# A recurrent block with an FP4 feed-forward: three-term down products, and three moves in the order of a step

## The chip, the cores and the metric

The kernel runs on one core of a Trainium2 chip. The metric is the device time of one execution in microseconds (us); the time of a version is the median of its runs.

## What is computed

The input x is 4 x 1024 x 256. It is normalised over its 256 channels, and two branches are added to it:

```python
x = x + attn(layernorm(x)) + ffn(layernorm(x))

# attn: RWKV-6. Five mixes of the token and the one before it (low-rank "LoRA" products),
# projections k, v, r, g, a decay w, a scan over time in 4 heads of 64, group norm, gate, Wo
S = exp(-exp(w_t)) * S + k_t^T v_t          # y_t = r_t (S + u k_t^T v_t)

# ffn: both operands of each product are rounded to FP4 in blocks of 16
h = silu(q(x) @ q(w_gate).T) * (q(x) @ q(w_up).T)      # 704 hidden channels
ffn = q(h) @ q(w_down).T
```

## The kernel before, in words

Time is cut into 8 steps of 128 tokens, each for the 4 batch rows at once. The whole kernel is written by hand: each engine (PE, ACT, DVE, POOL, SP) has its own list of instructions in a fixed order, and semaphores join them. A step has two parts on each engine, `front(step)` and `levels(step)`, and the end has a `finish`. The loop over steps 2 to 6 runs on the chip; steps 0, 1 and 7 are written out.

The front of a step finishes the recurrence of the step before (`recurrence`), makes the LoRA products, the five mixes and the projections of its own step, and in between does the second half of the feed-forward of the step before. The levels build the scan inside the 128 tokens as seven levels of small products, 1 token to 64 tokens apart: each level's products on PE (`level`, line 384) are followed by a decay on DVE (`rescale`, line 1095) and a masked copy (`keep_level`, line 1124); between them stands the first half of the step's own feed-forward.

The feed-forward goes by batch row b = 0 to 3. For a row, `gate_up` makes two half rows (u = 2b and 2b + 1), each 12 products of 352 columns in the type fp32r: operands are split into a high and a low part, and each product is made in three terms, high x high, high x low and low x high. ACT and DVE form the hidden row, DVE scales it by blocks (`ffn_scale`) and rounds it (`ffn_round`), POOL multiplies the scales back (`scale_hidden`), PE transposes the row into the PSUM tile `ft` (`hidden_transposes`, line 366), ACT copies it to SBUF (`hidden`, line 762), PE multiplies it with the down weights in fp32 (`down`, line 377; six products of 256 columns, each recorded as two), and DVE adds the result to the output (`add_down`, line 1077). `hidden_transposes(b)` waits for `add_down(b - 1)` (semaphore `s_fo`), since both use `ft`.

In the front, PE's order around the change is: recurrence, transposes of row 0, `gate_up` 4, `down` 0, the state products (line 490), LoRA products (lines 497, 500), `gate_up` 5, transposes of row 1, first mixes (line 328), `down` 1, decay products (line 530), mix of v, projection of k (line 339), decay (line 543), transposes of y and of row 2, `gate_up` 6, `down` 2, mix of r, projection of v (line 563), output projection (line 447), mix of g, `gate_up` 7, projections of r and g, transposes of the rounded input (`head_transposes_q`, line 311). In the levels: level 0, the bonus products (line 611), level 1, transposes of row 3, `gate_up` 0, level 2, `down` 3, level 3, and so on.

DVE's order in the front: `y_bonus`, `shift_mix`, product 4, `add_down` 0, `y_stats`, `add_state`, `head_sums`, product 5, streams of the decay and k mixes (`stream`, line 1032), `add_down` 1, scale row 2, stream v, round row 2, `head_norm`, `head_stats`, `decay_tree`, `gated`, `add_down` 2, product 6, stream r, `head_round`, `add_attention`, stream g, product 7, scale row 3, `products`, round row 3. In the levels: rescale 0, bonus, `input_low` (line 1120), rescale 1, and then the levels' copies between products of the feed-forward, to the scaling and rounding of rows 0 and 1.

POOL adds the input to each mix behind its stream (`add_x_decay`, `add_x`, lines 1344 to 1354). `ACT` makes five tanh of the LoRA products (lines 811 to 815).

Of the kernel before, what the change touches and what calls it, by code (L numbers as in the profile page):

```python
# [26 lines left out]
P = 128  # L27
# [87 lines left out]
def build(nc, x, vecs, w_lora, b_lora, td_a, td_b, w_proj, w_gu, w_dn, ident, masks, head_ones, out):  # L115
    with ExitStack() as ctx:
# [20 lines left out]
        wdn = sb("wdn", [P, KT, C])  # L137
# [49 lines left out]
        hxt = in_raw(KT * P).rearrange("p (t c) -> p t c", c=P)  # L187
# [20 lines left out]
        s_k, s_v, s_r, s_g, s_ktok, s_z0 = sem("s_k"), sem("s_v"), sem("s_r"), sem("s_g"), sem("s_ktok"), sem("s_z0")  # L208
# [4 lines left out]
        s_xql, s_wlo, s_sdec = sem("s_xql"), sem("s_wlo"), sem("s_sdec")  # L213
# [87 lines left out]
        def _(pe):  # L301
# [118 lines left out]
            def weight_transposes(g):  # L420

                pieces, tiles = weight_groups[g]
                pe.wait_ge(s_wsc, pieces)
                if 2 <= g < GU_GROUPS:
                    pe.wait_ge(s_wev, g - 1)
                    pe.wait_ge(s_wlo, g - 1)
                if g > GU_GROUPS:
                    pe.wait_ge(s_wev, g)
                to = ft if g % 2 or g >= GU_GROUPS else gu
# [42 lines left out]
            def front(step, tail=True):  # L472
# [80 lines left out]
                pe.wait_ge(s_dec, through(step))  # L553
# [28 lines left out]
                head_transposes_q(step)  # L582
# [19 lines left out]
            def levels(step, more=True, tail=True):  # L602

                level(step, 0)

                if tail:
                    pe.wait_ge(s_hxt, through(step - 1, 4) - 1)
                for hb in range(HBS):
                    c0 = 2 * (hb // B)
                    for t in (slice(0, HS), slice(HS, L)):  # L610
                        mm = pe.matmul(ft[t, hb * HS:(hb + 1) * HS], rk[:, hb, t], consts[:, c0:c0 + HS], start=True, stop=True)
                mm.then_inc(s_bonmm, 1)
                level(step, 1)
# [12 lines left out]
                if not tail:  # L626
                    weight_transposes(GU_GROUPS + 1)
                gate_up(step, 2)
                level(step, 5)
                gate(step, 3)  # L630
                level(step, 6)
                up(3)
                if not tail:
                    pe.wait_ge(s_wev, len(weight_groups))

# [15 lines left out]
        def _(act):  # L651
# [68 lines left out]
            def weight_copy(g):  # L720

                _, tiles = weight_groups[g]
                act.wait_ge(s_wt, g + 1)
                src, n = (ft if g % 2 or g >= GU_GROUPS else gu), len(tiles) // 2
                if g < GU_GROUPS:
                    act.copy(wgu_hi[:, :, 4 * g * P:(4 * g + n) * P].rearrange("p h (j c) -> p j h c", c=P),
                             src[:, 0:2 * n * P].rearrange("p (j h c) -> p j h c", h=HALVES, c=P)).then_inc(s_wev, 1)
                elif tiles[-1][1] == P:
                    act.mul(wdn[:, 0:n, :], src[:, 0:n * C].rearrange("p (t c) -> p t c", c=C), 1.0 / 6.0).then_inc(s_wev, 1)
                else:  # L730
                    act.mul(wdn[:, KT - n:KT - 1, :], src[:, 0:(n - 1) * C].rearrange("p (t c) -> p t c", c=C), 1.0 / 6.0).then_inc(act_own, act_did.one())
                    act.mul(wdn[0:REST, KT - 1, :], src[0:REST, (n - 1) * C:n * C], 1.0 / 6.0).then_inc(s_wev, 1)
# [29 lines left out]
            def hidden(step, b):  # L762
# [5 lines left out]
                act.copy(hxt[:, 0:KT - 1, :], ft[:, 0:(KT - 1) * P].rearrange("p (t n) -> p t n", n=P)).then_inc(act_own, act_did.one())  # L768
                act.copy(hxt[0:REST, KT - 1, :], ft[0:REST, (KT - 1) * P:KT * P]).then_inc(s_hxt, 1)  # L769
# [16 lines left out]
            def front(step, tail=True):  # L786
                prev = step - 1
                if tail:
# [15 lines left out]
                    silu(prev, 4)  # L804
                if not tail:
                    weight_abs(1)
                    weight_abs(2)
                act.wait_ge(s_lora, through(step))
# [4 lines left out]
                act.activation(lh[0:HS, 2], pair[0][HS:P, 0:N], ACT.Tanh).then_inc(act_own, act_did.one())  # L813
                act.activation(lh[0:HS, 1, 0:N // 2], pair[0][0:HS, N:N + N // 2], ACT.Tanh).then_inc(act_own, act_did.one())
                act.activation(lh[0:HS, 1, N // 2:N], pair[0][HS:P, N:N + N // 2], ACT.Tanh).then_inc(s_lh, 1)
                if tail:
                    silu(prev, 5)
                    hidden(prev, 1)
# [19 lines left out]
                for h in range(HALVES):  # L838
                    act.activation(ee[:, h, :].rearrange("p (t n) -> p t n", t=2), pair[1][:].rearrange("p (t h n) -> p h t n", t=2, h=HALVES)[:, h], ACT.Exp,
                                   bias=vec[:, TD_MIU + h:TD_MIU + h + 1]).then_inc(act_own, act_did.one())  # L840
                if tail:
                    hidden(prev, 2)
                act.wait_ge(act_own, act_did.total())
# [96 lines left out]
        def _(v):  # L940
# [56 lines left out]

            def head_sums(step):
# [22 lines left out]
            def shift_mix(step):  # L1021
                v.wait_ge(s_dx, through(step))
                if later(step):
                    v.wait_ge(s_lora, before(step))
# [169 lines left out]
            def first_front(step):  # L1194
# [30 lines left out]
            def front(step):  # L1225
# [5 lines left out]
                y_stats(prev)  # L1231
                add_state(prev)
# [25 lines left out]
            def finish(step):  # L1258
# [4 lines left out]
                ffn_product(step, 5)  # L1263
                ffn_scale(step, 2)
# [4 lines left out]
                ffn_scale(step, 3)  # L1269
                ffn_round(step, 3)  # L1270
                gated(step)
                add_down(step, 2)
                add_attention(step)
                add_down(step, 3)

            def levels(step, tail=True):
# [5 lines left out]
                keep_level(step, 0)  # L1282
                keep_level(step, 1)
# [3 lines left out]
                if tail:  # L1287
                    add_down(step - 1, 3)
                rescale(step, 3)
# [5 lines left out]
                rescale(step, 4)  # L1295
                row_scales(step, 0)
# [6 lines left out]
                ffn_scale(step, 1)  # L1303
                ffn_round(step, 1)
# [186 lines left out]
```

## Time and profile before

| | us |
|---|---|
| median of 3 runs | 670.21 (668.93 to 670.26) |
| profiled execution, its own time | 672.22 |
| its span, first to last instruction | 670.4 |
| PE busy (matmuls) | 620.8 |
| DVE busy | 559.5 |
| ACT busy | 315.1 |
| POOL busy | 270.9 |

The mean granted clock of TensorE was 0.985 of full speed. Busy time is the time in which an engine worked on at least one instruction; PE's matmuls overlap, so that the distance from one start to the next is what one costs, and the duration of a record is longer. In the timeline a row is a run of like instructions of one engine: the start, the duration from the first start to the last end, the line, what is written from what, and how many records; in brackets how long the engine had stood idle before it and whom it waited for.

### The profile page before, as it was taken

To read this page: it belongs to the slowest core of one execution; us is meant where nothing else is said; L and a number is where in the kernel's file an instruction comes from. 1 tells how busy PE (TensorE), PEld (TensorE's weight loads), DVE (VectorE), ACT (ScalarE), POOL (GpSimd) and SP (SyncE) were. 2 spreads that over 40 slices of the span, in tenths; PEclk is the share of its full clock that TensorE was granted. 3 is DMA by queue.
4 is the path that set the end of the run, shared out by engine and by line. 5 is a ranking of instruction groups with operands and counts; after the bars stand their busy time and mean duration, and the time that the engine had idled before them with its cause. 6 is when DMAs were issued, how large, how long until landed. Compare 5 with 4: busy or idle time off the path is not lost.

```text
span 670.4 us, 16571 instructions
## 1 busy us (share of the span) xinstructions
PE 620.8 (93%) x7034; PEld 458.9 (68%) x7034; DVE 559.5 (83%) x919; ACT 315.1 (47%) x578; POOL 270.9 (40%) x160
## 2 busy tenths in 40 slices
PE   1576999999999999999999999999999999999987
PEld 0233687668857787668857688667867688677975
DVE  5799688988889778987889779987889788887793
ACT  3233275632737355542827346542737236542621
POOL 3355035641275215741274314750365313840151
PEclk9998899999999999999999999999999999999998
DMA  8100000010000200020000100010000000000000
GB/s 286 65 0 0 3 3 1 0 56 11 3 1 0 57 11 2 1 55 12 2 0 1 57 11 1 1 55 12 3 0 1 25 12 1 1 23 3 11 0 31
DMA packets 13689, 13.75 MB, mean 21 GB/s; under 512 B 1648, under 2 KB 13360, under 8 KB 13616
## 3 DMA queue, kind: packets, MB, share of 16 engines
q1 hardware_dynamic: 12784, 12.42, 5.8%
q8 instruction: 55, 0.90, 0.6%
q10 hardware_dynamic: 832, 0.27, 0.2%
q14 instruction: 18, 0.15, 0.1%
HBM read 8.50 MB, written 4.19 MB: 19 GB/s over the span
## 4 chain that ended last, share of the span: by engine, by line
PE 76%; DVE 9%; POOL 7%; issue 5%; ACT 1%; DMA 1%; POOLq 0%; DVEq 0%; ACTq 0%
PE gu L348 16%; PE pair L339 12%; PE ft L381 9%; PE pair L417 7%; PE pair L447 4%; PE pair L563 4%; PE pair L328 4%; PE ft L374 3%; POOL xx L1354 3%; PE pair L497 3%; PE pair L459 2%; PE pair L468 2%; DVE rk_all L1105 2%; DVE xx L1039 2%; PE pair L308 1%
## 5 line engine op out<-in xcount | busy, mean ns | idle before, releaser
L1360 POOL TENSOR_TENSOR raw<-hv,hsc 128x704 f32<-128x704 f32 x32 | 45.4, 1418 | 145.5 <-DVE hv L958 145.5
L381 PE MATMUL ft<-wdn,raw 128*128 128x256 f32 (+1 forms) x384 | 95.9, 391 | 1.5 <-ACT raw L769 0.9
L339 PE MATMUL pair<-xx,wproj 128*128 128x512 f32 x192 | 90.6, 623 | 7.0 <-POOL xx L1354 7.0
L1354 POOL TENSOR_TENSOR xx<-xx,xnt 128x1024 f32<-128x1024 f32 x32 | 78.1, 2441 | 40.6 <-DVE xx L1039 40.6
L348 PE MATMUL gu<-wgu_hi,xqt_hi 128*128 128x352 f32 x256 | 89.6, 350 | 1.8 <-DVE hv L1054 1.7
L381 PEld LDWEIGHTS ft<-wdn,raw 128*128 128x128 f32 (+1 forms) x384 | 68.5, 189 | 25.1 <-issue 10.6
L348 PE MATMUL gu<-wgu_hi,xqt_lo 128*128 128x352 f32 x256 | 82.6, 323 | 0.0
L348 PE MATMUL gu<-wgu_lo,xqt_hi 128*128 128x352 f32 x256 | 82.5, 322 | 0.0
L1105 DVE TENSOR_TENSOR rk_all<-rk_all,dt 128x1024 f32<-128x1024 f32 x48 | 58.9, 1227 | 26.4 <-PE pair L417 26.1
L339 PEld LDWEIGHTS pair<-xx,wproj 128*128 128x128 f32 x192 | 37.1, 199 | 55.6 <-issue 48.1
L742 ACT ACTIVATE sg<-gu 128x352 f32<-128x352 f32 x64 | 29.7, 465 | 87.0 <-PE gu L348 85.5
L1039 DVE SCALAR_TENSOR_TENSOR xx<-pair,vec,dxt 128x512 f32<-128x512 f32 x80 | 55.3, 741 | 5.0 <-PE pair L328 5.0
L417 PEld LDWEIGHTS pair<-rk_all 64*64 64x64 f32 x3072 | 49.3, 134 | 14.1 <-issue 9.3
L417 PE MATMUL pair<-rk_all 64*64 64x32 f32 x3072 | 54.5, 220 | 3.7 <-DVE rk_all L1105 3.4
L348 PEld LDWEIGHTS gu<-wgu_hi,xqt_hi 128*128 128x128 f32 x256 | 48.0, 188 | 12.3 <-issue 8.6
L1423 POOL TENSOR_TENSOR raw<-vv,bon 128x1024 f32<-128x1024 f32 x8 | 15.2, 1904 | 97.4 <-DVE rk_all L1105 97.4
L1054 DVE TENSOR_TENSOR hv<-gu,sg 128x352 f32<-128x352 f32 x64 | 33.1, 518 | 18.9 <-ACT sg L742 12.6
L348 PEld LDWEIGHTS gu<-wgu_lo,xqt_hi 128*128 128x128 f32 x256 | 48.2, 188 | 0.0
L348 PEld LDWEIGHTS gu<-wgu_hi,xqt_lo 128*128 128x128 f32 x256 | 48.1, 188 | 0.0
L956 DVE SCALAR_TENSOR_TENSOR hv<-hmg,hv 128x704 f32<-128x704 bf16 x32 | 37.1, 1160 | 7.8 <-ACT hmg L750 7.7
L328 PE MATMUL pair<-lh,wblora 32*128 32x512 f32 x160 | 36.8, 657 | 5.4 <-ACT vv L861 2.0
L1370 POOL TENSOR_TENSOR gns<-gns,expo 128x16 f32<-128x16 f32 x8 | 23.3, 2911 | 42.0 <-DVE gns L988 42.0
(152 smaller groups left out, 1261.0 us busy)
## 6 DMA issues: line engine op xcount, KB each, us to landing
xl<-in_x SPq DMA_DIRECT2D x8, 512.0 KB, 4.5
out<-raw SPq DMA_DIRECT2D x8, 384.0 KB, 5.0
wproj<-in_w_proj SPq DMA_DIRECT2D x1, 1280.0 KB, 6.5
out<-raw SPq DMA_DIRECT2D x8, 128.0 KB, 1.7
raw<-in_w_gu SPq DMA_DIRECT2D x1, 768.0 KB, 5.9
raw<-in_w_dn SPq DMA_DIRECT2D x1, 704.0 KB, 6.5
raw<-in_w_gu SPq DMA_DIRECT2D x1, 640.0 KB, 7.6
wblora<-in_b_lora SPq DMA_DIRECT2D x10, 32.0 KB, 5.5
```

Of the source, the lines that this page charges most:

```text
L328: return pe.matmul(to[:, h * N:(h + 1) * N], wblora[rows, t, h * P:(h + 1) * P], lh[rows, t, :], start=True, stop=True)
L339: mm = pe.matmul(to[:, h * N:(h + 1) * N], wproj[:, w, k, h * P:(h + 1) * P], xx[:, f, k, :], start=(k == 0), stop=(k == HALVES - 1))
L348: mm = pe.matmul(gu[:, part * 512:part * 512 + HI], xs[:, k, b * L:(b + 1) * L], ws[:, k, c0:c0 + HI], start=(n == 0), stop=(n == len(term ...
L381: mm = pe.matmul(dn, hxt[0:w, t, :], wdn[0:w, t, :], start=(t == 0), stop=(t == KT - 1))
L417: mm = pe.matmul(to[half, c0:c0 + HS // 2].rearrange("p (n m) -> p n m", m=m), kk[rows, hb, half], odd, start=True, stop=True)
L742: act.activation(sg[:, u % 2, :], gu[:, 0:HI], ACT.Silu).then_inc(s_sg, 1)
L956: v.scalar_tensor_tensor(blocks, binade, FLAT, blocks, ALU.max, ALU.add).then_inc(dve_own, dve_did.one())
L1039: ins = v.scalar_tensor_tensor(xx[:, f, h, :], src[:, h * N:(h + 1) * N], lam, dxt[:, h, :], ALU.add, ALU.mult)
L1054: v.tensor_tensor(hidden_blocks(u), blocked(gu[:, 512:512 + HI]), blocked(sg[:, u % 2, :]), ALU.mult).then_inc(s_hm, 1)
L1105: v.tensor_tensor(odd_even, odd_even, bcast(over, m), ALU.mult).then_inc(s_up, 1)
L1354: pool.tensor_tensor(x3, x3, xnt0, ALU.add).then_inc(s_xx, 1)
L1360: pool.tensor_tensor(blocked(hx[:, b % 2, :]), row_blocks(b), bcast(hsc[:, b % 2, 0, :], BLOCK), ALU.mult).then_inc(s_hx, 1)
```

## The change

The down product is made in three one-pass terms of type fp32r, as the gate and up products are already. For this the down weights and the transposed hidden row are kept as a high and a low part. The high part of a row is ACT's copy as before; the low part is new on DVE (`hidden_low`: PSUM minus the high part, two instructions), as are the low parts of the weights (`weight_low_down`, once each for two groups of weights in step 0). `down` waits for the low part. The low part of row 0 stands on DVE between the scaling and the rounding of row 1, row 1's between `y_stats` and `add_state`, row 2's between `head_stats` and `decay_tree`, and row 3's between the copies of levels 0 and 1.

Moves: row 1's transposes stand ahead of the LoRA products on PE, and ACT's copy of them ahead of the five tanh; the LoRA products signal ACT in two parts; the mix of r waits for the first exponential of the decay and not for the second; the transposes of the rounded input stand behind level 0; the bonus products have 16 columns and not 64; in step 0 `shift_mix` stands ahead of a weight rounding.

```diff
-        wdn = sb("wdn", [P, KT, C])
+        wdn_hi = sb("wdn_hi", [P, KT, C], F32R)
+        wdn_lo = sb("wdn_lo", [P, KT, C], F32R)
+        hxt_hi = sb("hxt_hi", [P, KT, P], F32R)
+        hxt_lo = sb("hxt_lo", [P, KT, P], F32R)
...
             def down(step, b):
-                pe.wait_ge(s_hxt, before(step, 4) + b + 1)
-                for t in range(KT):
+                pe.wait_ge(s_hlo, before(step, 4) + b + 1)
+                terms = [(hs, ws, t) for t in range(KT) for hs, ws in ((hxt_hi, wdn_hi), (hxt_hi, wdn_lo), (hxt_lo, wdn_hi))]
+                for n, (hs, ws, t) in enumerate(terms):
                     w = P if t < KT - 1 else REST
-                    mm = pe.matmul(dn, hxt[0:w, t, :], wdn[0:w, t, :], start=(t == 0), stop=(t == KT - 1))
+                    mm = pe.matmul(dn, hs[0:w, t, :], ws[0:w, t, :], start=(n == 0), stop=(n == len(terms) - 1))
                 mm.then_inc(s_dn, 1)
...
                 if tail:
+                    hidden_transposes(prev, 1)
                     pe.wait_ge(s_y, through(prev))
                 pe.wait_ge(s_xm, through(step))
                 for k in range(HALVES):
-                    pe.matmul(pair[0][:, 0:N], walora[:, k, 0:P], xmt[:, k, :], start=(k == 0), stop=(k == HALVES - 1))
+                    mm = pe.matmul(pair[0][:, 0:N], walora[:, k, 0:P], xmt[:, k, :], start=(k == 0), stop=(k == HALVES - 1))
+                mm.then_inc(s_lora, 1)
...
                 if tail:
                     gate_up(prev, 5)
-                    hidden_transposes(prev, 1)
...
-                pe.wait_ge(s_dec, through(step))
+                pe.wait_ge(s_ee, through(step, 2))
                 mix(R_MIX, pair[1])
...
                 project(pair[0], 3, G_MIX).then_inc(s_gmm, 1)
-                head_transposes_q(step)
...
                 level(step, 0)
+                head_transposes_q(step)
...
-                        mm = pe.matmul(ft[t, hb * HS:(hb + 1) * HS], rk[:, hb, t], consts[:, c0:c0 + HS], start=True, stop=True)
+                        mm = pe.matmul(ft[t, hb * HS:hb * HS + BLOCK], rk[:, hb, t], consts[:, c0:c0 + BLOCK], start=True, stop=True)
...
+            def hidden_low(step, b):
+                v.wait_ge(s_hxt, before(step, 4) + b + 1)
+                if b or later(step):
+                    v.wait_ge(s_dn, before(step, 4) + b)
+                v.tensor_tensor(hxt_lo[:, 0:KT - 1, :], ft[:, 0:(KT - 1) * P].rearrange("p (t n) -> p t n", n=P),
+                                hxt_hi[:, 0:KT - 1, :].bitcast(F32), ALU.subtract).then_inc(dve_own, dve_did.one())
+                v.tensor_tensor(hxt_lo[0:REST, KT - 1, :], ft[0:REST, (KT - 1) * P:KT * P], hxt_hi[0:REST, KT - 1, :].bitcast(F32),
+                                ALU.subtract).then_inc(s_hlo, 1)
...
                 weight_round(0)
-                weight_round(1)
                 v.wait_ge(s_early, 16 * EARLY_LOADS)
                 shift_mix(step)
+                weight_round(1)
...
                 y_stats(prev)
+                hidden_low(prev, 1)
                 add_state(prev)
...
                     head_stats(step + 1)
+                hidden_low(prev, 2)
                 decay_tree(step)
...
                 keep_level(step, 0)
+                if tail:
+                    hidden_low(step - 1, 3)
                 keep_level(step, 1)
...
                 ffn_scale(step, 1)
+                hidden_low(step, 0)
                 ffn_round(step, 1)
```

## Rows read from the trace of the kernel before

**Rows 1.** The page, the chain that ended last, by engine.

```profile
PE 76%; DVE 9%; POOL 7%; issue 5%; ACT 1%; DMA 1%; POOLq 0%; DVEq 0%; ACTq 0%
```

**Rows 2.** Stretches, a steady step: busy us of PE, PEld, DVE, ACT, POOL; granted clock; DMA.

```profile
324.60:401.20 76.60, 75.64 (x883) 56.54 (x884) 65.48 (x110) 38.82 (x74) 32.17 (x18) 1.00 0.05 16
```

**Rows 3.** Timeline of PE in that step: start, us, what, records.

```profile
333.06 2.95 PE L381 MATMUL ft<-wdn,raw 128*128 128x256 f32 x12
...
337.02 1.98 PE L497 MATMUL pair<-xmt,walora 128*128 128x512 f32 x4
...
341.99 0.82 PE L374 MATMUL ft<-consts,raw 128*128 128x128 f32 x6
342.76 1.14 PE L328 MATMUL pair<-lh,wblora 32*128 32x512 f32 x8
...
349.38 3.67 PE L339 MATMUL pair<-xx,wproj 128*128 128x512 f32 x8 [0.27 <-POOL xx L1354]
...
357.67 2.95 PE L381 MATMUL ft<-wdn,raw 128*128 128x256 f32 x12
...
365.16 3.62 PE L447 MATMUL pair<-wproj,xmt 128*128 128x256 f32 x16
...
390.04 1.14 PE L417 MATMUL pair<-rk_all 64*64 64x32 f32 x64
```

**Rows 4.** Timeline of PE, two neighbouring one-pass products of `gate_up` 4.

```profile
332.74 0.32 PE L348 MATMUL gu<-wgu_lo,xqt_hi 128*128 128x352 f32 x1
332.90 0.33 PE L348 MATMUL gu<-wgu_hi,xqt_lo 128*128 128x352 f32 x1
```

**Rows 5.** Instruction groups of DVE by shape: busy us, mean ns, idle before.

```profile
L1122 DVE TENSOR_TENSOR xqt_lo<-gu,xqt_hi 128x1024 fp32r<-128x1024 f32 x8 | 9.7, 1214 | 0.0
...
L995 DVE TENSOR_TENSOR wgu_lo<-gu,wgu_hi 128x768 fp32r<-128x768 f32 x1 | 1.0, 952 | 0.0
```

**Rows 6.** Timeline of DVE in the same step.

```profile
328.37 0.89 DVE L952 SCALAR_TENSOR_TENSOR hv<-hv,hsc 128x704 f32<-128x704 f32 x1
330.12 1.64 DVE L956 SCALAR_TENSOR_TENSOR hv<-hmg,hv 128x704 f32<-128x704 bf16 x1 [0.86 <-ACT hmg L750]
...
332.60 1.22 DVE L1150 TENSOR_TENSOR yy<-pair,raw 128x1024 f32<-128x1024 f32 x1
...
336.05 0.42 DVE L1082 TENSOR_TENSOR xl<-ft,xl 128x256 f32<-128x256 f32 x1 [0.24 <-PE ft L381]
...
343.23 0.53 DVE L1054 TENSOR_TENSOR hv<-gu,sg 128x352 f32<-128x352 f32 x1 [0.87 <-ACT sg L742]
343.96 2.72 DVE L1039 SCALAR_TENSOR_TENSOR xx<-pair,vec,dxt 128x512 f32<-128x512 f32 x4 [0.20 <-PE pair L328]
...
358.92 2.37 DVE L1089 TENSOR_TENSOR dt<-dt 128x512 f32<-128x512 f32 x7
...
383.38 1.23 DVE L1105 TENSOR_TENSOR rk_all<-rk_all,dt 128x1024 f32<-128x1024 f32 x1
...
387.56 1.20 DVE L1105 TENSOR_TENSOR rk_all<-rk_all,dt 128x1024 f32<-128x1024 f32 x1
```

**Rows 7.** Timeline of ACT and of POOL in the same step.

```profile
331.05 0.26 ACT L769 COPY raw<-ft 64x128 f32<-64x128 f32 x1
...
329.00 2.01 POOL L1342 TENSOR_TENSOR dxt<-xnt 128x1024 f32<-128x1024 f32 x1 [0.50 <-ACT xnt L660]
```

**Rows 8.** Timeline of PE, the bonus products of the same step.

```profile
380.69 1.15 PE L611 MATMUL ft<-consts,ee 128*64 128x64 f32 x32
```

**Rows 9.** Timeline of DVE in step 0, the first stream.

```profile
32.62 2.73 DVE L1039 SCALAR_TENSOR_TENSOR xx<-pair,vec,dxt 128x512 f32<-128x512 f32 x4 [3.58 <-PE pair L328]
```

**Rows 10.** The finish: timeline of PE, then one stretch (columns as in rows 2).

```profile
659.06 1.48 PE L374 MATMUL ft<-consts,raw 128*128 128x128 f32 x6 [2.13 <-POOL raw L1360]
660.33 4.74 PE L447 MATMUL pair<-wproj,xmt 128*128 128x256 f32 x16
...
660.00:661.00 1.00, 1.00 (x5) 0.87 (x4) 0.00 (x0) 0.42 (x1) 0.00 (x0) 0.50 0.00 0
```

More of the change, by code:

```diff
@@ L767, in hidden @@
                     act.wait_ge(s_dn, before(step, 4))
-                act.copy(hxt[:, 0:KT - 1, :], ft[:, 0:(KT - 1) * P].rearrange("p (t n) -> p t n", n=P)).then_inc(act_own, act_did.one())
-                act.copy(hxt[0:REST, KT - 1, :], ft[0:REST, (KT - 1) * P:KT * P]).then_inc(s_hxt, 1)
+                act.copy(hxt_hi[:, 0:KT - 1, :], ft[:, 0:(KT - 1) * P].rearrange("p (t n) -> p t n", n=P)).then_inc(act_own, act_did.one())
+                act.copy(hxt_hi[0:REST, KT - 1, :], ft[0:REST, (KT - 1) * P:KT * P]).then_inc(s_hxt, 1)
             def both(ap):
@@ L804, in front @@
                     silu(prev, 4)
+                    hidden(prev, 1)
                 if not tail:
@@ L807, in front @@
                     weight_abs(2)
-                act.wait_ge(s_lora, through(step))
+                act.wait_ge(s_lora, before(step, 2) + 1)
                 if later(step):
@@ L813, in front @@
                 act.activation(lh[0:HS, 2], pair[0][HS:P, 0:N], ACT.Tanh).then_inc(act_own, act_did.one())
+                act.wait_ge(s_lora, through(step, 2))
                 act.activation(lh[0:HS, 1, 0:N // 2], pair[0][0:HS, N:N + N // 2], ACT.Tanh).then_inc(act_own, act_did.one())
@@ L817, in front @@
                     silu(prev, 5)
-                    hidden(prev, 1)
                 else:
@@ L839, in front @@
                     act.activation(ee[:, h, :].rearrange("p (t n) -> p t n", t=2), pair[1][:].rearrange("p (t h n) -> p h t n", t=2, h=HALVES)[:, h], ACT.Exp,
-                                   bias=vec[:, TD_MIU + h:TD_MIU + h + 1]).then_inc(act_own, act_did.one())
+                                   bias=vec[:, TD_MIU + h:TD_MIU + h + 1]).then_inc(s_ee, 1)
                 if tail:
                     hidden(prev, 2)
-                act.wait_ge(act_own, act_did.total())
+                act.wait_ge(s_ee, through(step, 2))
                 act.activation(dt[:, 0:HBS * L], ee[:].rearrange("p h n -> p (h n)"), ACT.Exp, scale=-1.0).then_inc(s_dec, 1)
@@ L996, in weight_low, with weight_low_down @@
                                 wgu_hi[at].rearrange("p h (j c) -> p j h c", c=P).bitcast(F32), ALU.subtract).then_inc(s_wlo, 1)
+            def weight_low_down(g):
+                v.wait_ge(s_wev, g + 1)
+                _, tiles = weight_groups[g]
+                n = len(tiles) // 2
+                whole = n if tiles[-1][1] == P else n - 1
+                at = slice(0, whole) if whole == n else slice(KT - n, KT - 1)
+                ins = v.scalar_tensor_tensor(wdn_lo[:, at, :], ft[:, 0:whole * C].rearrange("p (t c) -> p t c", c=C), 1.0 / 6.0,
+                                             wdn_hi[:, at, :].bitcast(F32), ALU.mult, ALU.subtract)
+                if whole < n:
+                    ins.then_inc(dve_own, dve_did.one())
+                    ins = v.scalar_tensor_tensor(wdn_lo[0:REST, KT - 1, :], ft[0:REST, whole * C:n * C], 1.0 / 6.0,
+                                                 wdn_hi[0:REST, KT - 1, :].bitcast(F32), ALU.mult, ALU.subtract)
+                ins.then_inc(s_wlo, 1)
+            def hidden_low(step, b):
[6 more added lines that the diff above has]
+                                ALU.subtract).then_inc(s_hlo, 1)
             def head_sums(step):
@@ L1023, in shift_mix @@
                 if later(step):
-                    v.wait_ge(s_lora, before(step))
+                    v.wait_ge(s_lora, before(step, 2))
                 for h in range(HALVES):
@@ L1263, in finish @@
                 ffn_product(step, 5)
+                hidden_low(step, 1)
                 ffn_scale(step, 2)
@@ L1269, in finish @@
                 ffn_scale(step, 3)
+                hidden_low(step, 2)
                 ffn_round(step, 3)
@@ L1272, in finish @@
                 add_down(step, 2)
+                hidden_low(step, 3)
                 add_attention(step)
@@ L1295, in levels @@
                 rescale(step, 4)
+                if not tail:
+                    weight_low_down(GU_GROUPS + 1)
                 row_scales(step, 0)
```

15 lines of the change are left out of this document (9 added, 6 removed).

## The prediction
> **What bounds the kernel now.** I read the chain of work that ended last, then one steady step in the stretches view, then that step engine by engine on the timeline. The chain is PE for three quarters of the span [rows 1]. In the step that begins at 324.6 us PE is busy for 75.6 of 76.6 us and DVE for 65.5 [rows 2]: PE has next to no gap, but DVE has only 11 us of room, and DVE works in a fixed order with waits of its own. So I ask of every edit two things: what PE saves, and whether DVE, which now has to deliver one more operand to each down product, is there in time. All times below are from that one step; seven steps are of this form; step 0 and the finish are costed apart.
>
> **What the down product costs and would cost.** A down product is 12 records (six fp32 products, two records each); the two in [rows 3] take 2.95 us each, of which about 2.9 is room on the engine. The new one is 18 one-pass products of 256 columns. The trace has one-pass products of 352 columns only; they start 0.16 us apart [rows 4]. Bounds: 0.16 as they are (18 x 0.16 = 2.9, nothing saved) and 0.16 x 256/352 = 0.116 (2.1). I take 0.12, so 2.2, because the distance goes with the columns where the weights are loaded alongside; saved 0.7 each, 22 us for the 32 of them if PE alone set the pace.
>
> **What the low part costs.** hidden_low is two DVE subtractions from PSUM, 640 columns and 128 columns. The same operation takes 1.214 us at 1024 columns and 0.952 at 768 [rows 5], 1.02 ns a column, so 0.82 and 0.30; with the overlap of 0.08 between neighbours that is some 0.95 us of DVE and 1.04 until PE may start. Four in a step are 3.8 us; DVE would be busy for 69.3 us of a step in which PE has 75.6 - 4 x 0.7 = 72.8 to do. That fits as a sum, so the places decide.
>
> **Row 0.** Before, DVE ends the second row's normalise at 329.26, waits 0.86 for ACT and starts the rounding at 330.12, whose first pass takes 1.64 [rows 6]. Now hidden_low(0) stands ahead of the rounding and needs ACT's copy of the transposed row, which ends at 331.31 [rows 7]. DVE stands for 2.1 us instead of 0.86, subtracts until 332.3, and rounds until 334.0 (two passes of 0.9, less the overlap) instead of 332.6, where the next work begins [rows 6]. I take the rounding's first pass without the stretch, because POOL's difference, beside which it took 1.64, ends at 331.01 [rows 7]. The Trainium skill, SBUF — State Buffer, "Who interferes with whom", says that a DVE instruction with two SBUF inputs waits for a GpSimd instruction that reads SBUF, and one with a single SBUF input does not. By that rule the low pass, which has one input in PSUM, stays at 0.95 beside POOL; if it stretched as the rounding did, each would be 0.75 longer and the sum some 5 us higher. Lateness behind it: 1.4 us.
>
> **Row 1 and LoRA.** add_down(0) could have started at 335.81 (it waited 0.24 for PE until 336.05 [rows 6]); now 337.25, ending at 337.67. Row 1's transposes, moved ahead of the LoRA products, need this add. PE: row 0's product and the state product fill 333.06 to 337.02 [rows 3], now until 336.3; then PE stands 1.4 us, transposes (0.77, [rows 3]) and starts LoRA at 338.4, 1.4 late. LoRA to the mixes took 342.76 - 337.02 = 5.74 us, now 4.97 without the transposes: mixes at 343.4, 0.6 late. The split LoRA semaphore lets ACT begin three of its five tanh about 1 us earlier; that just covers the transposes that no longer stand between, and gains nothing more. On ACT row 1's copy moves ahead of the tanh, into time in which ACT waits for LoRA: nothing; without that wait it would cost its 0.9. No DMA moves, and POOL's and SP's orders stay.
>
> **Mixes to project K.** DVE from the end of add_down(0) (336.4) to the first stream (343.96) has 6.5 us of work, 0.87 and 0.20 being waits [rows 6]. Now it starts at 337.6, with hidden_low(1) 0.95 more: stream at 345.0, 1.0 late. Project K waits for POOL behind that stream already (0.27 idle, [rows 3]), so it goes from 349.38 to about 350.2, and the 0.7 of row 1's product is not seen: PE waits for POOL instead.
>
> **Row 2: the price of the change.** hidden_low(2) stands behind head_norm and head_stats, which end where the decay tree starts, 358.92 [rows 6]. DVE is 0.5 to 0.9 late here (the wait at add_down(1) takes 0.4 of the 1.0, a stretch beside POOL gives some back), so 359.75; low part done at 360.8. PE reached this product at 357.67 [rows 3], now at 358.5, and stands for 2.3 us. The old one ended at 360.55 (357.67 + 2.9), the new one ends at 363.05: 2.5 us late. From there to the last projection PE runs through, so this stays. The mix of R no longer waits for the decay, only for its first exponentials: worth nothing, both were done before PE came.
>
> **Level 0 and row 3.** The query transposes (1.0 us) now stand behind level 0, so the first rescale comes about 1 us earlier in the chain. But the second rescale (383.38, [rows 6]) stands behind input_low, which needs those transposes and ACT's copy: only 0.2 of it remains, 2.3 late. The bonus products, 16 columns for 64, took 1.15 [rows 8]; bounds 0 (they are set by their weights: 64 level products of 32 columns take 1.14 [rows 3]) and 0.8; either way it is hidden behind input_low. hidden_low(3) adds 1.0 ahead of the third rescale, which ended at 388.76 and now ends at 392.1. Level 3 began at 390.04, set by row 3's product [rows 3]; now the rescale sets it: 392.15, 2.1 late. After that the order is unchanged: **2.1 us a step**, 14.7 for seven.
>
> **The ends.** In step 0 DVE shifts ahead of a weight rounding; it idled 3.58 us for the first mix [rows 9] and would get about 2.7 of it back, less 0.6 for the two low parts of the down weights, which stand among its levels (about 2 us of DVE at the rate of [rows 5], the rest of it in gaps where DVE waits for PE): -2.1. In the finish three low parts (2.9) stand in the chain to the last row's transposes, with 0.4 of waits for ACT: +3.3, less 0.7 for the last product: +2.6. With bounds of 0 and twice these terms the ends give between -1 and +6. Sum: -2.1 + 14.7 + 2.6 = **+15.2 us**. The profiled execution had a span of 670.4 and took 672.2; it lies 2.0 above the median of 670.2, so against the median the forecast is **685.4**.
>
> **Rivals.** *(a) The clock falls too.* At the finish PE stood for 2.13 us, and afterwards the granted clock was 0.50, 1.2 GHz [rows 10]; six transposes took 1.48 for 0.82 and 16 output products 4.74 for 3.62 [rows 3, 10], 1.8 us together. My stall at row 2 is as long. Price 7 x 1.8 = 12.6: 698. Against it: the rest of a step is denser than the finish, and a stall nearer 1.4 may not do it. The Trainium skill, TensorE: Matmul & The Clock Gate, "HAM oscillation", describes this for bursts of products between waits; by it the loss would come back in every step, which is what this rival counts. *(b) Faster.* DVE's sum fits (69.3 in 72.8). If the low part of row 2 is there when PE comes, at 358.5 by the walk, that is if DVE is over 2 us earlier than I have it, PE's saving is seen: all of it 670.2 - 22 = 648, half of it 659. It decides at one place, PE's start of row 2's product against the end of hidden_low(2). For it: much of DVE's time there is stretch beside POOL (the normalise of head_norm and the rounding), which can fall otherwise. *(c) The one-pass products start 0.16 apart*, so that the change of terms saves nothing. Only row 2's and the last product show it: 0.7 x 8 = 5.6, 691. *(d)* Row 0's and row 2's stalls and PE's saving cancel: 670.
>
> **Numbers.** Forecast 0.40, (a) 0.22, (c) 0.08, (b) 0.26, (d) 0.04. A measurement here tells about 0.2% (1.3 us) from nothing: slower 0.70, faster 0.26, same 0.04. The slower cases' own range is 678 to 699; for 8 in 10 I go down to 660, which leaves out the better half of (b) and the tail of (a).
>
> **What the next profile would show.** Right: records of the down product 0.12 apart; PE waiting for DVE's low part at row 2 for about 2 us and at row 1's transposes for the add for over 1; the low part at 0.8 and 0.3 us; DVE busy near 69 of a step of 78.5. Wrong: no wait at row 2's product and a step of 73 to 75 us (b), a granted clock under 1.00 in the middle of the kernel (a), products 0.16 apart (c).

## The result and the profile after

The changed kernel takes **689.13 us** (median of 4 runs, 688.52 to 692.12) where the kernel before, beside it, took 669.57 (665.96 to 670.26): a ratio of **1.032** with a 95% interval of 1.029 to 1.035. The profiled execution took 689.29 us with a span of 687.5 and a mean granted clock of 0.980. One correction to the text above: the steps 2 to 6 do not run as a loop on the chip; all eight steps are written out. No number of the prediction hangs on it.

A step is read from the first product of the recurrence, PE's product with the state (line 459 before, 463 after), to that of the next step. Before: 76.43 us for each of the seven. After: 83.51 for step 1, 78.69 on average for steps 2 to 6, 77.63 for the last. Step 1 starts at 91.00 instead of 95.35, and the finish, from the start of the last recurrence to the end, takes 41.9 instead of 40.08. So the span's 17.1 us are: -4.35 (step 0), +7.1 (step 1), 5 x 2.26, +1.2 (last step), +1.8 (finish).

The page after: the engines' busy time, and the chain that ended last, by engine; the chain answers to [rows 1].

```profile
PE 612.4 (89%) x7226; PEld 463.5 (67%) x7226; DVE 587.1 (85%) x986; ACT 316.4 (46%) x578; POOL 268.6 (39%) x160
...
PE 57%; DVE 33%; issue 6%; ACT 2%; POOL 1%; DMA 1%; DVEq 0%; ACTq 0%; POOLq 0%
```

PE has 8.4 us less to do (620.8 before) and DVE 27.6 more (559.5 before), and DVE's share of the chain went from 9% to 33%: PE now waits for DVE at several places. Two stretches, step 1 and a steady step (busy us of PE, PEld, DVE, ACT, POOL; granted clock; DMA); the second answers to [rows 2]:

```profile
91.00:174.50 83.50, 78.96 (x905) 59.89 (x904) 69.28 (x118) 39.05 (x73) 31.86 (x18) 0.94 0.05 14
...
331.90:410.60 78.70, 74.15 (x907) 56.77 (x906) 69.13 (x118) 38.86 (x73) 31.98 (x18) 1.00 0.05 15
```

In the steady step PE is busy for 1.5 us less than in [rows 2] and the step is 2.1 longer: PE stands still for 4.5 us where it stood for 1.0. Where it stands is in PE's timeline of that step, which answers to [rows 3, 8]:

```profile
340.33 0.28 PE L384 MATMUL ft<-wdn_hi,hxt_hi 128*128 128x256 f32 x1
340.44 0.28 PE L384 MATMUL ft<-wdn_lo,hxt_hi 128*128 128x256 f32 x1
...
341.98 0.28 PE L384 MATMUL ft<-wdn_hi,hxt_lo 128*128 128x256 f32 x1
342.19 0.38 PE L384 MATMUL ft<-wdn_hi,hxt_hi 64*128 64x256 f32 x1
342.42 0.28 PE L384 MATMUL ft<-wdn_lo,hxt_hi 64*128 64x256 f32 x1
...
344.94 0.84 PE L376 MATMUL ft<-consts,raw 128*128 128x128 f32 x6 [1.04 <-DVE xl L1113]
345.62 1.88 PE L502 MATMUL pair<-xmt,walora 128*128 128x512 f32 x4
350.56 1.14 PE L330 MATMUL pair<-lh,wblora 32*128 32x512 f32 x8
357.52 3.67 PE L341 MATMUL pair<-xx,wproj 128*128 128x512 f32 x8 [0.43 <-POOL xx L1397]
368.14 0.39 PE L384 MATMUL ft<-wdn_hi,hxt_hi 128*128 128x256 f32 x1 [2.17 <-DVE hxt_lo L1026]
390.97 1.11 PE L616 MATMUL ft<-consts,ee 128*64 128x16 f32 x32
399.56 1.13 PE L420 MATMUL pair<-rk_all 64*64 64x32 f32 x64
```

The one-pass products of 256 columns start 0.12 us apart. At the last, 64-row part of a row the distances are 0.21 and 0.23 before they are 0.12 again, so that the product takes 2.41 us (340.33 to the state product at 342.74) and not 2.2. At rows 1 and 2, where the first product too is followed by a gap, it takes 2.54 and 2.53. PE stands 1.04 us at row 1's transposes, for the add of row 0, and 2.17 at row 2's product, for its low part. DVE's timeline of the same step says why; it answers to [rows 6]:

```profile
338.61 0.82 DVE L1024 TENSOR_TENSOR hxt_lo<-ft,hxt_hi 128x640 fp32r<-128x640 f32 x1 [2.08 <-ACT hxt_hi L775]
339.35 0.27 DVE L1026 TENSOR_TENSOR hxt_lo<-ft,hxt_hi 64x128 fp32r<-64x128 f32 x1
339.55 0.87 DVE L963 SCALAR_TENSOR_TENSOR hv<-hmg,hv 128x704 f32<-128x704 bf16 x1
341.26 1.22 DVE L1181 TENSOR_TENSOR yy<-pair,raw 128x1024 f32<-128x1024 f32 x1
344.38 0.41 DVE L1113 TENSOR_TENSOR xl<-ft,xl 128x256 f32<-128x256 f32 x1
352.10 2.72 DVE L1070 SCALAR_TENSOR_TENSOR xx<-pair,vec,dxt 128x512 f32<-128x512 f32 x4
367.07 0.82 DVE L1024 TENSOR_TENSOR hxt_lo<-ft,hxt_hi 128x640 fp32r<-128x640 f32 x1
...
390.16 1.95 DVE L1136 TENSOR_TENSOR rk_all<-rk_all,dt 128x1024 f32<-128x1024 f32 x1 [0.60 <-PE pair L420]
393.36 1.23 DVE L1136 TENSOR_TENSOR rk_all<-rk_all,dt 128x1024 f32<-128x1024 f32 x1
```

DVE stands 2.08 us for ACT's copy ahead of row 0's low part (ACT ends it at 338.58; it answers to [rows 7]), then rounds row 1 and comes to row 0's add late. Row 2's transposes begin on PE at 363.23, but DVE comes to its low part only at 367.07. The same two places in the whole kernel, in the waits of PE (total, times, longest):

```profile
PE ft L384 <- DVE hxt_lo L1026: 17.0, 9, 2.2
...
PE ft L376 <- DVE xl L1113: 9.3, 9, 1.4
```

The last step bears this out by itself: it prepares no next step, so that `head_stats` (0.88 us in a steady step) does not stand ahead of row 2's low part, and PE's wait there is 1.28 us; the step is 1.06 shorter than the ones before it.

The low part's two groups on DVE (busy, mean ns of one, idle before), with 19.7 us of waiting for ACT in all:

```profile
L1024 DVE TENSOR_TENSOR hxt_lo<-ft,hxt_hi 128x640 fp32r<-128x640 f32 x32 | 26.6, 830 | 19.7 <-ACT hxt_hi L775 19.7
L1026 DVE TENSOR_TENSOR hxt_lo<-ft,hxt_hi 64x128 fp32r<-64x128 f32 x32 | 8.7, 272 | 0.0
```

Step 1 has the same stall of 2.17 us, but here the granted clock fell behind it, from 1.00 to 0.50. PE's timeline of step 1:

```profile
127.26 0.39 PE L384 MATMUL ft<-wdn_hi,hxt_hi 128*128 128x256 f32 x1 [2.17 <-DVE hxt_lo L1026]
127.48 0.28 PE L384 MATMUL ft<-wdn_lo,hxt_hi 128*128 128x256 f32 x1
127.60 0.28 PE L384 MATMUL ft<-wdn_hi,hxt_lo 128*128 128x256 f32 x1
...
128.55 0.41 PE L384 MATMUL ft<-wdn_hi,hxt_hi 128*128 128x256 f32 x1
128.77 0.41 PE L384 MATMUL ft<-wdn_lo,hxt_hi 128*128 128x256 f32 x1
```

And one stretch of it (columns as above):

```profile
131.00:137.00 6.00, 6.00 (x14) 3.69 (x15) 4.80 (x6) 0.65 (x2) 2.49 (x1) 0.50 0.01 3
```

From 128.5 on the products are 0.21 apart: 1.2 GHz for 2.4. Step 1 is 4.8 us longer than the steps after it (83.51 for 78.69). Below are, from the finish, the last transposes and the output products, which answer to [rows 10], and the first stream of step 0, which answers to [rows 9]:

```profile
678.29 0.84 PE L376 MATMUL ft<-consts,raw 128*128 128x128 f32 x6 [0.61 <-DVE xl L1113]
678.97 3.62 PE L451 MATMUL pair<-wproj,xmt 128*128 128x256 f32 x16
```

```profile
29.26 2.73 DVE L1070 SCALAR_TENSOR_TENSOR xx<-pair,vec,dxt 128x512 f32<-128x512 f32 x4 [0.46 <-PE pair L330]
```

### The profile page after: what moved, and what is told of

Its sections match the earlier page's. It is cut to its first block, busy times and chain, and to the rows that moved or that the text cites. A ratio compares the mean times of both kernels' runs of the same rounds, so it can differ in the third digit from the quotient of the medians.

```text
span 687.5 us, 17054 instructions
## 1 busy us (share of the span) xinstructions
PE 612.4 (89%) x7226; PEld 463.5 (67%) x7226; DVE 587.1 (85%) x986; ACT 316.4 (46%) x578; POOL 268.6 (39%) x160
## 4 chain that ended last, share of the span: by engine, by line
PE 57%; DVE 33%; issue 6%; ACT 2%; POOL 1%; DMA 1%; DVEq 0%; ACTq 0%; POOLq 0%
PE gu L350 12%; PE pair L341 8%; PE pair L420 7%; PE ft L384 7%; DVE xx L1070 5%; PE pair L568 4%; PE pair L451 4%; PE ft L376 3%; DVE rk_all L1136 3%; PE pair L330 3%; DVE xv L959 2%; DVE hv L963 2%; DVE hv L959 2%; PE pair L463 2%; DVE xmt L1057 2%
## 5 line engine op out<-in xcount | busy, mean ns | idle before, releaser
L341 PE MATMUL pair<-xx,wproj 128*128 128x512 f32 x192 | 90.4, 622 | 8.3 <-POOL xx L1397 8.3
L1136 DVE TENSOR_TENSOR rk_all<-rk_all,dt 128x1024 f32<-128x1024 f32 x48 | 63.8, 1330 | 15.3 <-PE pair L420 15.3
L384 PE MATMUL ft<-wdn_hi,hxt_hi 128*128 128x256 f32 x192 | 61.1, 318 | 17.0 <-DVE hxt_lo L1026 17.0
L384 PEld LDWEIGHTS ft<-wdn_hi,hxt_hi 128*128 128x128 f32 x192 | 37.1, 193 | 29.7 <-DVE hxt_lo L1026 19.6
L384 PE MATMUL ft<-wdn_lo,hxt_hi 128*128 128x256 f32 x192 | 55.0, 287 | 0.0
L384 PE MATMUL ft<-wdn_hi,hxt_lo 128*128 128x256 f32 x192 | 55.0, 287 | 0.0
L1466 POOL TENSOR_TENSOR raw<-vv,bon 128x1024 f32<-128x1024 f32 x8 | 15.2, 1903 | 92.0 <-DVE rk_all L1136 92.0
L774 ACT CAST hxt_hi<-ft 128x640 fp32r<-128x640 f32 x32 | 22.2, 693 | 53.9 <-PE ft L376 53.9
L1024 DVE TENSOR_TENSOR hxt_lo<-ft,hxt_hi 128x640 fp32r<-128x640 f32 x32 | 26.6, 830 | 19.7 <-ACT hxt_hi L775 19.7
```

What stands on the lines that cost most here:

```text
L341: mm = pe.matmul(to[:, h * N:(h + 1) * N], wproj[:, w, k, h * P:(h + 1) * P], xx[:, f, k, :], start=(k == 0), stop=(k == HALVES - 1))
L384: mm = pe.matmul(dn, hs[0:w, t, :], ws[0:w, t, :], start=(n == 0), stop=(n == len(terms) - 1))
L1136: v.tensor_tensor(odd_even, odd_even, bcast(over, m), ALU.mult).then_inc(s_up, 1)
```

## The experiments

Four theories were set against each other. Theory 1, mine: the *places* of the low parts in DVE's fixed order set the time. Theory 2: the one-pass products themselves are the slow part. Theory 3: the moves cost time. Theory 4: DVE's sum of work counts, wherever it stands. All experiments start from the changed kernel; a step is that of steps 2 to 6 unless another is named, and ratios are to the kernel before.

**no_low.** The third term takes the high part of the row again, and the low parts are gone; this leaves the low part of the hidden row out of the computation.

```diff
-    terms = [... for hs, ws in ((hxt_hi, wdn_hi), (hxt_hi, wdn_lo), (hxt_lo, wdn_hi))]
+    terms = [... for hs, ws in ((hxt_hi, wdn_hi), (hxt_hi, wdn_lo), (hxt_hi, wdn_hi))]
-    pe.wait_ge(s_hlo, ...)
+    pe.wait_ge(s_hxt, ...)
-    hidden_low(...)
```

> Leaves out the low part of the hidden row: the 18 products stay, the third term takes the high part again, hidden_low is gone and the product waits for ACT's copy. Theory 1 (DVE's place for the low parts sets the time): PE's saving shows where POOL does not hide it; no wait at row 2's product, a step of 74.9 us, about 653 us in all (648 to 658). Theory 2 (18 one-pass products with their own weight loads are what is slow): no change to the changed kernel, 685 to 690. Theory 3 (the moved transposes and the level order cost the time): still over the kernel before, 672 or more.

**moves_only.** The down product in fp32 as before, no low parts, all the moves.

```diff
-    terms = [... three terms ...]
+    terms = [(hxt_hi, wdn_hi, t) for t in range(KT)]
-    hidden_low(...), weight_low_down(...)
```

> The moves alone: down products in fp32 as before, no low parts. Theory 1: PE stays full, a step of 75.9 to 76.4 us, step 0 some 4 to 5 us shorter than before, 662 to 667 us in all. Theory 3: a step of 77 us or more and over 675 us.

Both came out as theory 1 had them. no_low took 655.66 us, ratio 0.980 (0.976 to 0.985); moves_only 664.61, ratio 0.993 (0.990 to 0.996). Their steady steps, in the stretches view, no_low first:

```profile
315.00:389.80 74.80, 73.81 (x906) 56.73 (x904) 66.41 (x110) 38.84 (x73) 32.14 (x18) 1.00 0.05 16
```

```profile
319.00:395.20 76.20, 75.44 (x883) 56.19 (x883) 66.36 (x110) 38.90 (x73) 32.15 (x18) 1.00 0.06 16
```

The spans take the change apart: 670.4 before, 663.8 with the moves (-6.6), 653.8 with the one-pass terms (-10.0), 687.5 with the low parts (**+33.7**). The execution that was profiled before took 672.22, above its median; by the medians the three are -5.1 (from 669.73), -9.0 and +33.5. Theories 2 and 3 fall: each of the two parts alone gains. In a step the moves take 0.25 us off, the three-term product 1.35 (76.18 to 74.83), and the low parts add 3.86; the rest of the first gain lies in step 0, and 4.8 of the 33.7 in the clock of step 1. The four low parts are 4 x 0.95 = 3.8 us of DVE, so in this order they cost about as much time as they are work, though by the sums PE and DVE would have room for them. moves_only is faster than both kernels, than the one before by 0.7%.

**low2_early.** Row 2's low part one place earlier, ahead of seven small instructions.

```diff
+    hidden_low(prev, 2)
     if step + 1 < CHUNKS:
         head_stats(step + 1)
-    hidden_low(prev, 2)
```

> One exchange in DVE's order: the low part of row 2 ahead of head_stats (0.87 us). Theory 1: PE's wait at row 2's product falls from 2.17 to about 1.3 us and a step from 78.7 to 77.8; 682 to 684 us in all. Theories 2 and 3: no change, 687 to 690.

680.96 us, ratio 1.017 (1.013 to 1.022); the step is 77.79, 0.90 shorter, and PE's wait at row 2's product went from 2.17 to 1.27 in a steady step. The wait is shorter by what no longer stands ahead of the low part on DVE (0.88 us). The sum of DVE's work is unchanged, so theory 4 in its plain form falls here. Step 1 is 77.80 too: in the profiled execution no clock fell behind the shorter stall.

**sums_in_wait.** The head's sums and statistics of the step after the next, some 2.5 us of DVE, go into the wait of 2.08 us ahead of row 0's low part.

```diff
-    head_sums(step + 1)
     ffn_product(prev, 5)
...
-    head_stats(step + 1)
     hidden_low(prev, 2)
...
     ffn_scale(step, 1)
+    head_sums(step + 2)
+    head_stats(step + 2)
     hidden_low(step, 0)
```

> head_sums and head_stats of the next step (2.3 us of DVE) move from the front into the time in which DVE waits for row 0's copy (2.08 us), ahead of hidden_low(0); no work is added or taken away. Theory 1: DVE comes to hidden_low(2) some 1.8 us earlier, the wait at row 2's product falls under 0.5 us, a step of 76.9 us, 675 to 678 us in all. Theories 2 and 3: no change, 687 to 690.

A miss. 685.62 us (679.59 to 686.45), ratio 1.023 (1.017 to 1.029); the profiled execution is the fastest of the four, and the step in it is 78.05 where 76.9 was expected. In it the clock fell in no step; the other three ran at a mean clock of 0.977 to 0.982 for its 0.990, and no trace shows where it fell in them. PE's wait at row 2's product is 1.27 us, no shorter than in low2_early, and the one at row 1's transposes grew from 1.04 to 1.46. DVE's timeline, behind the second low part:

```profile
343.25 0.52 DVE L1080 TENSOR_TENSOR hv<-gu,sg 128x352 f32<-128x352 f32 x1 [0.54 <-ACT sg L743]
344.28 2.72 DVE L1065 SCALAR_TENSOR_TENSOR xx<-pair,vec,dxt 128x512 f32<-128x512 f32 x4 [0.51 <-PE pair L325]
```

The time that DVE gained in the front became two waits, for ACT and for the first mixes on PE, of 1.05 us together; and the moved work is 0.4 longer than the wait that was to hold it, so row 0's low part came later still. Time freed on DVE is worth something only up to the next place at which it waits anyway.

**ybonus_early.** One instruction of 1.22 us goes into that wait instead.

```diff
     ffn_scale(step, 1)
+    y_bonus(step)
     hidden_low(step, 0)
...
-    y_bonus(prev)
     shift_mix(step)
     ffn_product(prev, 4)
     add_down(prev, 0)
...
-    y_bonus(step)
     ffn_product(step, 4)
     y_stats(step)
```

> y_bonus (1.14 us of DVE) moves ahead of hidden_low(0), into the wait for row 0's copy; nothing else. Theory 1 (the chain row 0's copy, low part, rounding, add of row 0, row 1's transposes, LoRA): the 1.04 us for which PE waits at row 1's transposes are gone, a step falls from 78.7 to 77.8 us, the wait at row 2's product stays near 2; 681 to 684 us in all. Theory 4 (the sum of DVE's work is what counts, not its place): no change, 687 to 690.

Mostly a miss: 688.93 us, ratio 1.026 (1.020 to 1.032), step 78.47, only 0.22 shorter where 0.9 was expected. The group of `shift_mix` on DVE:

```profile
L1057 DVE SCALAR_TENSOR_TENSOR xmt<-dxt,vec,xnt 128x512 f32<-128x512 f32 x16 | 20.2, 1307 | 2.7 <-POOL dxt L1384 2.7
```

Its two instructions take 2.55 us in a steady step where they took 1.63 in the changed kernel. Now that `y_bonus` no longer stands between, both run beside POOL's scaling of row 1, where only the first did for 0.42 us; on both engines the instructions read two operands from SBUF. Of the 1.14 us that the move takes off DVE the stretch eats 0.92, and 0.22 is left. Whether that is the cause was tested by two further kernels.

**ybonus_early_shift.** `shift_mix` stands ahead of the rounding of row 1, while POOL idles.

```diff
     y_bonus(step)
     hidden_low(step, 0)
+    shift_mix(step + 1)
     ffn_round(step, 1)
...
-    shift_mix(step)
     ffn_product(prev, 4)
```

> ybonus_early with shift_mix moved from the start of the front into the gap between hidden_low(0) and the rounding of row 1, where POOL stands idle. In ybonus_early DVE had 1.14 us less to do ahead of row 1's add, but shift_mix ran beside POOL's scale_hidden(1) and took 2.55 instead of 1.63, so that only 0.2 was left and the step shortened by 0.22 (78.69 to 78.47). Theory 1 (DVE's order, from the rounding of row 1 to the first stream, sets this part): shift_mix takes 1.63 again, y_stats starts 0.9 earlier, step 77.6. Rival (the chain rounding, POOL's scaling, row 1's transposes, LoRA sets it): the rounding now ends 1.6 later, POOL's scaling ends at 12.4 us of the step, the transposes come only 0.3 earlier, step 78.2. If the stretch had nothing to do with the neighbour on POOL, shift_mix stays at 2.5 and the step is over 78.4.

**ybonus_early_add.** The front begins with `ffn_product(prev, 4)` and `add_down(prev, 0)`, and `shift_mix(step)` follows.

> ybonus_early with product 4 and add_down(0) ahead of shift_mix. DVE then stands about 1.0 us for the end of row 0's down product, the add ends 1.0 earlier, shift_mix runs behind POOL's scale_hidden(1) and takes 1.6 to 1.9. Theory 1 (DVE's order up to the first stream sets the time): y_stats starts 0.1 to 0.4 later, step 78.5 to 78.9. Rival (the add, row 1's transposes and LoRA set it): LoRA 0.6 earlier, step 77.9.

The group of `shift_mix` in the first:

```profile
L1052 DVE SCALAR_TENSOR_TENSOR xmt<-dxt,vec,xnt 128x512 f32<-128x512 f32 x16 | 12.2, 799 | 2.7 <-POOL dxt L1380 2.7
```

The first has steps of 77.63 as theory 1 said (but 80.8, 79.15 and 79.09 for steps 1, 3 and 5; the two last at a mean clock of 0.98), and 682.62 us, ratio 1.019 (1.015 to 1.023). The second took 683.76 us (a single run); in it `shift_mix` is short as well (809 ns), DVE waits for row 0's product, and its steps are 78.47 to 78.50 (79.98 for step 1, where the clock fell), the same as in ybonus_early. PE's wait at row 1's transposes, 0.82 us in ybonus_early, is gone there and the step is no shorter: the earlier add is worth nothing by itself. So it is DVE's order from the rounding to the first stream that sets this part, and the stretch was the cause of the miss.

**down2_late.** PE makes row 2's product behind the mix of r and the projection of v, and DVE adds it later.

```diff
     gate_up(prev, 6)
-    down(prev, 2)
     ... mix of r, projection of v ...
+    down(prev, 2)
     output_projection(prev)
...
     head_round(step)
+    add_down(prev, 2)
     add_attention(prev)
```

> Row 2's product stands behind the mix of r and the projection of v on PE, its add behind head_round on DVE; the low parts stay where they are. Theory 1: PE works in the 2.17 us that it stood; the projection of v then waits about 0.75 us for ACT's affine, a step falls to 77.0 us, and without the stall the clock stays up in step 1 too (4.8 us there): 671 to 677 us in all. Theory 4: no change, 687 to 690.

678.88 us, ratio 1.014 (1.010 to 1.018); step 77.38, 1.3 shorter, a little less than expected (77.0). The finish, 44.7 us for 41.9, gave some of it back: the clock stood at 0.50 in it twice for 3.4 us and not once. The 2.17 us at row 2's product are gone, and step 1 shows no fallen clock. What is late next is ACT's affine step, for which the projection of v now waits; waits of PE:

```profile
PE pair L567 <- ACT xmt L786: 6.0, 7, 0.9
```

**tr1_back.** Row 1's transposes and ACT's copy of them go back behind `gate_up` 5 and its silu, where they stood in the kernel before.

```diff
-    hidden_transposes(prev, 1)
     pe.wait_ge(s_y, through(prev))
...
     gate_up(prev, 5)
+    hidden_transposes(prev, 1)
```

> Row 1's transposes go back behind gate_up 5, and ACT's copy of them behind the tanh, as in the kernel before; the low part stays between y_stats and add_state. Theory 1: DVE then waits some 2.9 us for that copy with add_state, head_sums and the streams behind it, and the mixes on PE wait for add_state; a step of 81.2 to 81.6 us, 705 to 710 us in all. If the moved transposes are what costs (theory 3): faster than the changed kernel, under 686.

A single run, 715.57 us, longer than the 705 to 710 expected; steps of 82.06 for the 81.2 to 81.6 expected, and three longer ones (83.19, 85.0 and the last, 82.63). Waits of PE, and the wait in one steady step on PE's timeline:

```profile
PE pair L330 <- DVE state L1213: 23.8, 7, 3.4
```

```profile
276.50 2.09 PE L330 MATMUL pair<-lh,wblora 32*128 32x512 f32 x8 [3.40 <-DVE state L1213]
```

DVE waits at row 1's low part for transposes that come late, and the first mixes wait 3.4 us for the state that DVE adds behind it. Behind this wait the granted clock fell to 0.50 in each of the seven steps, so that the mixes took 2.09 us for 1.14, and mixes and row 1's product together 5.07 for 3.61. With the low parts on DVE this move is not a gain but a need: without it a step is 3.4 us longer, of which 1.5 are the clock.

**combo.** ybonus_early and down2_late together, and ACT's affine step ahead of the second exponential of the decay instead of behind it.

> Both moves of the two runs before, and ACT's affine ahead of the decay's second exponential, so that the projection of v finds it done. Theory 1: a step of 75.3 us, between the moves alone (76.2) and the kernel without low parts (74.8); 657 to 663 us in all, faster than the kernel before and than the moves alone. If DVE's work itself were the bound: a step no shorter than 77 us, over 672.

672.09 us (12 runs), ratio 1.004 (1.001 to 1.006), step 76.60: 2.1 us off the changed kernel's step, but 1.3 less than expected. 0.9 of that is the stretch of `shift_mix` (2.55 us here too), which was understood only afterwards.

**combo_shift.** combo with `shift_mix` where ybonus_early_shift has it.

> combo with the same move of shift_mix. Theory 1: step 76.60 less 0.9 is 75.7, seven steps 6 us, time about 666. Rival (row 1's transposes and LoRA set it): step 76.3, time about 670. No effect: 672.

664.88 us (663.80 to 667.64, 12 runs), ratio **0.993** (0.991 to 0.995), as expected; the steps are 75.75 to 75.80, the last 75.63. A steady step in the stretches view:

```profile
319.80:395.50 75.70, 74.10 (x905) 56.78 (x904) 69.20 (x118) 38.68 (x73) 32.00 (x18) 1.00 0.05 16
```

DVE does the same work as in the changed kernel (69.20 for 69.13) and the step is 2.9 us shorter. All that differs is where the work stands, on DVE, PE and ACT. Against no_low, which has the order of the changed kernel, the low parts now cost 0.93 us a step and not 3.86; the new order without low parts was not run. The full change is then faster than the kernel before, and as fast as moves_only (664.61), not faster: what the one-pass terms save in a step, 1.35, is little more than what their low parts still cost, 0.93, and the 0.4 a step (75.76 for 76.18) goes again at the ends: step 1 starts at 92.5 for 90.4, and the finish takes 43.1 for 40.1. In part this is the clock: in step 0 it fell to 0.50 once more than in moves_only (from 84.5 to 87.9), in the finish it stood at 0.50 for 7.8 us and not 3.8, and the execution profiled here was the slowest of the twelve.

## Why the prediction was right

The time, 685.4 for 689.13, came out by the mechanism forecast in the steps; at the ends and for the clock it came out by luck, as said below. Step by step, on the steady step (distances from the step's start are compared, 324.61 before and 331.88 after):

- **Row 0**: forecast a wait of 2.1 us on DVE and 1.4 of lateness; measured 2.08, and the next work begins 9.38 us into the step for 7.99, 1.39 late. The rounding's first pass, which I had taken without its stretch, took 0.87 for 1.64.
- **Low part**: forecast 0.82 and 0.30; measured 0.82 and 0.27. By the Trainium skill, SBUF — State Buffer, "Who interferes with whom", a DVE instruction with at most one input in SBUF, outside the modes that use both ports, does not contend with POOL. The trace agrees as far as it goes: the larger pass, whose other input is in PSUM, took 0.82 at rows 1 and 2 with a POOL instruction beside it for 0.65 us, and 0.82 and 0.86 at rows 0 and 3 with POOL idle; the POOL instructions beside it were small ones, of 16 and 4 columns.
- **Row 1 and LoRA**: forecast a stall of 1.4, LoRA 1.4 late, mixes 0.6, first stream 1.0, project K 0.85; measured 1.04, 1.33, 0.53, 0.87, 0.87.
- **Row 2**: forecast a stall of 2.3 us and 2.5 of lateness behind it; measured 2.17, and the product ends 38.8 us into the step for 35.95, 2.8 late: the product takes 2.5 and not 2.2.
- **Levels**: forecast the second rescale 2.3 late and level 3 2.1 late; measured 2.7 and 2.25. The first rescale takes 1.95 for 1.23 because it now runs beside POOL's scaling; I had not looked whether an instruction that comes earlier meets another neighbour. The shorter bonus products gained nothing (1.11 for 1.15), as said.
- **Steady step**: forecast +2.1; measured +2.26. DVE busy 69.1 for 69.3.

Three terms were mis-sized. *The saving of a down product*, 0.7 us, is 0.47 at row 0 and 0.35 at row 2, by the gaps at the 64-row part and behind the first product; no_low's 1.35 us a step for four products agrees.

*The ends.* Step 0 gave 4.35 back and not 2.1. Here are the first mixes and the last projection of step 0, before and then after:

```profile
30.79 1.80 PE L328 MATMUL pair<-lh,wblora 32*128 32x512 f32 x8 [1.72 <-ACT lh L815]
...
66.03 6.68 PE L339 MATMUL pair<-xx,wproj 128*128 128x512 f32 x8 [3.10 <-POOL xx L1354]
```

```profile
28.07 1.14 PE L330 MATMUL pair<-lh,wblora 32*128 32x512 f32 x8 [1.21 <-ACT lh L823]
...
62.79 5.37 PE L341 MATMUL pair<-xx,wproj 128*128 128x512 f32 x8 [1.98 <-POOL xx L1397]
```

The first mixes start 2.72 us earlier, just as forecast (2.7). But before, the granted clock stood at 0.50 during most of them (from 31.1 to 34.5) and now at 1.00, so that the first stream starts 3.36 earlier [rows 9]; and in the last projection it stood at 0.50 from 65.3 to 72.1 before, and now only until 66.8. Together this is some 2.0 of the 4.35, and nothing in the forecast had it. The low parts of the weights, for which I took 0.6 off, cost 0.4: the third rescale of step 0 starts 4.72 earlier than before, the fourth, behind the first of them, 4.32.

The finish cost 1.8 for 2.6, also in another way than forecast. Its last transposes start 32.7 us into it for 28.7, 4.0 late for the 3.3 forecast. But before, the clock was at 0.50 for these transposes and the first output products [rows 10], and now it is at 0.50 from 674.4 to 677.8, ahead of them, where row 2's product takes 4.0 us for 2.5: from the last transposes to the start of the last product it is now 3.95 us for 5.85.

Together the ends came to -2.5, 3.0 us better than forecast and outside the -1 to +6 that the prediction gave them. Those bounds do not follow from its terms: -2.1 and +2.6, taken at 0 and at twice, give -4.2 to +5.2.

*The clock*: rival (a) had the clock fall behind row 2's stall in all seven steps for 1.8 us each. It fell in one step of seven, for 4.8 us. So in the forecast's sum this was missing, and the two errors largely cancel: -2.5 in place of +0.5 at the ends, and +4.8 of the clock. That they do is luck; the price of a steady step is not. Of the 3.7 us between forecast and median 1.9 lie in the spans (+17.1 for +15.2); the rest comes of the profiled executions, of which the one before lay 2.0 above its median and the one after did not.

By the Trainium skill, TensorE: Matmul & The Clock Gate, "HAM oscillation", a loop that runs in bursts between waits loses its clock again and again. The trace agrees for step 1 and not for the six steps after it.

The other rivals: (b), that DVE would be in time at row 2, needs DVE over 2 us earlier there; the profile shows PE standing 2.17 us. low2_early and down2_late bear out that this place was the right one to look at, since each takes most of a microsecond or more off a step by it alone. (c), products 0.16 apart, is out: they are 0.12 apart. (d), that stalls and saving cancel, is out too: a steady step is 2.26 longer.

## What to carry to other kernels

An operand that a second engine must now deliver is priced by what stands ahead of it in that engine's order, not by what it takes: the same 3.8 us of DVE cost 3.86 us a step in one order of the engines and 0.93 in another. Before filling a wait with work, look at what that work's neighbours will run beside afterwards, and at the next wait of the same engine. And time the parts of a mixed change apart: here two of three parts gained 16.6 us of span, and the third took 33.7. Before calling a gain at the ends understood, compare the granted clock of the same products before and after.

## What was not expected of the hardware

- A stall of 2.17 us ahead of the same product left the granted clock at 1.00 in six steps and was followed by 0.50 in one. In the other kernels that keep the stall it showed in one step of seven (ybonus_early, 83.3 us; ybonus_early_add, 79.98), in two (tr1_back, 83.19 and 85.0) or in three (ybonus_early_shift, 79.1 to 80.8). In the profiled executions of low2_early and sums_in_wait, which shorten it to 1.27, and of down2_late, which removes it, no step shows it. Behind tr1_back's wait of 3.40 us at the first mixes the clock fell to 0.50 in all seven steps. What sets the difference between steps was not tried.
- DVE instructions with two operands in SBUF took longer beside a POOL instruction with two operands in SBUF: `shift_mix` 1307 ns on average in ybonus_early, where it runs beside POOL's scaling, and 799 in ybonus_early_shift, with POOL idle, the first rescale of a step 1.95 us and 1.23. The larger pass of the low part, with one operand in PSUM, took 0.81 to 0.87 over all 32 in the changed kernel.
- One-pass products of 256 columns are 0.12 us apart at 128 rows, but where 64-row products follow there are gaps of about 0.1 us each at the change and behind the first of them.
